# Attention kernel with a tile router: squares, router scores and values move to ScalarE, and batch 0's scores go ahead of batch 1's preparation

### What does this kernel compute?

```python
x = x + attn(layernorm(x))
x = x + ffn(layernorm(x))

def attn(x):                       # per batch
    q, k, v = split(x @ w_qkv.T)   # 16 heads of 8
    q, k = rope(rms_norm(q) * q_w), rope(rms_norm(k) * k_w)
    a = softmax(causal(q @ k.T * 8 ** -0.5))
    return (a @ v) @ w_proj.T

def ffn(x):                        # per token: one of 64 tiles
    cluster = argmax(calibrate(x @ cluster_sigs.T))       # of 8
    tile = argmax(calibrate(x @ sigs.T) in cluster)       # of 8
    comp = tanh(gelu(x @ w1 + b1) @ w2 + b2)              # two numbers
    mag = relu(comp @ spline_w1[tile] + spline_b1[tile]) @ spline_w2[tile] + spline_b2[tile]
    return layernorm(x + mag * directions[tile] * scale) * gamma + beta
```

### What does the change do?

- ScalarE, which copies the projected q and k out of PSUM, also squares them from PSUM into sq; VectorE's squaring and its semaphore go. ScalarE writes the values straight into vaug, which gets three buffers and another layout (wproj's rows and the normalisation follow it); GpSimd's move_values and values go.
- ScalarE copies the router's scores (s = 14); VectorE did (s = 13). norm2 writes xf directly, and GpSimd's copy from xf1 goes.
- In the prologue batch 1 is projected and copied ahead of batch 0's transposes. The transposes and splits of q and k of batch 1 move behind the first slots of batch 0 (first_body). Batch 2's work in body 0 moves by some slots. The masks that only the other branch uses are apart from the others.
- In the branch that runs scores use 48 rows of a stack where they used 51. The memsets of stk and stq go.

```diff
@@ PE @@
-                                         stk[64 * hh:64 * hh + SROWS, j, gg, kb * P:(kb + 1) * P],
-                                         stq[64 * hh:64 * hh + SROWS, j, gg, kb * P:T], start=(n == 0), stop=False)
+                                         stk[64 * hh:64 * hh + depth, j, gg, kb * P:(kb + 1) * P],
+                                         stq[64 * hh:64 * hh + depth, j, gg, kb * P:T], start=(n == 0), stop=False)
...
-                    pe.wait_ge(v_ready, n + 1)
+                    pe.wait_ge(z_copied, max(b + 1, 2) * TT)
...
-                                           vaug[:, kb, 4 * j + c, :],
+                                           vaug[:, b % 3, kb, at:at + VW],
...
             norm_transposed(1)
+            for t in range(TT):
+                project(1, t)
             qk_transposed(0, 0)
             qk_transposed(0, 1)
-            for t in range(TT):
-                project(1, t)
-            qk_transposed(1, 0)
-            qk_transposed(1, 1)
...
+            def first_body(exact):
+
+                for s in range(NQ * SLOTS):
+                    j = s // SLOTS
+                    bb, jj = (0, j + 1) if j < NQ - 1 else (1, 0)
...
+                    scores(bb, jj, s % SLOTS, exact)
+                    if s % SLOTS > 0:
+                        attend(0, j, (0, 2, 1, 3)[s % SLOTS - 1])
+                    if s in (1, 2):
+                        qk_transposed(1, s - 1)
+                    if s == 4:
+                        norm_transposed(2)
+                    if s in (6, 8, 10, 12):
+                        project(2, (s - 6) // 2)
+                    if s == 14:
+                        pair_transposed(0, 0, rest_done, 4)
+                    if s in (17, 19):
+                        qk_transposed(2, (s - 17) // 2)
@@ ACT @@
                 if t == 0 and later(i, 1):
                     act.wait_ge(zn_done, i)
-                    act.wait_ge(v_moved, i)
+                    act.wait_ge(qkr_done, i)
+                if t == 0 and i >= 3:
+                    act.wait_ge(pv_done, (i - 2) * NQ)
                 bank = projection_bank(i, t)
                 nc.scalar.activation(zqk[:, t, :], bank[:, 0:2 * D], ACT.Copy)
-                nc.scalar.activation(vtok[:, 0, t, :], bank[:, 2 * D:3 * D], ACT.Copy).then_inc(z_copied, 1)
+                nc.scalar.activation(sq[:, t, :], bank[:, 0:2 * D], ACT.Square)
+                v = vaug[:, i % 3, t, 0:8 * VP].rearrange("p (m i w) -> p m i w", i=2, w=2 * HV)[:, :, :, 0:HD]
+                nc.scalar.activation(v, bank[:, 2 * D:3 * D].rearrange("p (m i d) -> p m i d", i=2, d=HD), ACT.Copy)\
+                  .then_inc(z_copied, 1)
...
+            def copy_scores(i):
+
+                act.wait_ge(sc_done, i + 1)
...
+                nc.scalar.activation(sc[:, :, :].rearrange("p t n -> p (t n)"), psC[:, 0:TT * NSC], ACT.Copy)\
+                  .then_inc(sc_copied, 1)
...
                         if s == 14:
+                            copy_scores(b - 1)
                             gate_exp(b - 1, 0)
...
             norm_heads(0)
+            for t in range(TT):
+                copy_projected(1, t)
             first_parts(0, 0)
             first_parts(0, 1)
-            for t in range(TT):
-                copy_projected(1, t)
             norm_heads(1)
-            norm1(2)
-            first_parts(1, 0)
-            first_parts(1, 1)
@@ DVE @@
                 dve.wait_ge(z_copied, i * TT + (2 * a + 2))
-                if later(i, 1):
-                    dve.wait_ge(ss_done, 2 * i + (a - 1))
-                ncv.tensor_tensor(sq[:, ts, :], zqk[:, ts, :], zqk[:, ts, :], ALU.mult).then_inc(sq_done, 1)
-                dve.wait_ge(sq_done, 2 * i + (a + 1))
...
+            def first_body(exact):
+
+                for s in range(NQ * SLOTS):
...
+                    if s == 1:
+                        norm1(2)
+                    if s == 2:
+                        split(1, 0)
+                    if s == 3:
+                        split(1, 1)
+                        prepare_signatures()
+                    if s == 5:
+                        copy_norm(2)
+                        norm1_stats(3)
+                    if s == 8:
+                        head_sums(2, 0)
+                    if s == 10:
+                        copy_pair(0, 0)
+                        norm1(3)
...
             norm1_stats(0)
             norm1(0)
+            prepare_masks(0)
             copy_norm(0)
             norm1_stats(1)
             prepare_rotation()
-            prepare_gates()
+            norm1(1)
             head_sums(0, 0)
             head_sums(0, 1)
-            norm1(1)
+            copy_norm(1)
             head_norm(0)
             rotate_cos(0)
-            copy_norm(1)
+            prepare_masks(1)
             rotate_sum(0)
+            prepare_gates()
             split(0, 0)
             split(0, 1)
-            prepare_masks()
             head_sums(1, 0)
             head_sums(1, 1)
+            prepare_exact_masks()
             head_norm(1)
             rotate_cos(1)
             norm1_stats(2)
             rotate_sum(1)
-            split(1, 0)
-            split(1, 1)
-            norm1(2)
-            prepare_signatures()
@@ POOL @@
-            ncg.memset(stk[:, :, :, :], 1.0)
-            ncg.memset(stq[:, :, :, :], 0.0)
             ncg.memset(vaug[:, :, :, :], 0.0).then_inc(zeros_ready, 1)
...
-            def values(b, j):
...
-            def move_values(i):
...
-            def store_xf(i):
```

More of the change, by code:

```diff
@@ L54 @@
 VW = 32
-HW = VW // 2
+HV = HD + 1
+VP = 4 * HV
+VN = 8 * VP + VW - VP + HV
 NP2 = NQ // 2
@@ L160, in build @@
         stk = sb("stk", [P, NQ, 2, T], BF16)
-        vaug = sb("vaug", [P, TT, H, VW])
+        vaug = sb("vaug", [P, 3, TT, VN])
         pt = sb("pt", [P, 2, SLOTS * SW])
         oT = sb("oT", [P, 2, T])
-        rec = sb("rec", [P, TT, 8])
+        rec = sb("rec", [P, 4 * TT, 2])
         on = sb("on", [P, TT, D])
@@ L260, in over_batches, with later_batches @@
             for b in range(B):
+                body(b)
+        def later_batches(eng, body):
+            for b in range(1, B):
                 body(b)
@@ L304, in _ @@
             sp.dma_start(sig[:, :], sig_d).then_inc(w_in, 16)
-            sp.dma_start(wproj[:, :], wproj_d).then_inc(w_in, 16)
+            for u in range(8):
+                src = 64 * (u % NP2) + 16 * (u // NP2)
+                sp.dma_start(wproj[16 * u:16 * u + 16, :], wproj_d[src:src + 16, :]).then_inc(w_in, 16)
             sp.dma_start(wsc[:, NCL + NTILE:NSC], cw1_d).then_inc(w_in, 16)
@@ L424, in scores @@
             def scores(b, j, s, exact):
+                depth = SROWS if exact else ROWS
                 g = b * (NQ * SLOTS) + (j * SLOTS + s)
@@ L490, in router_transposed @@
             def router_transposed(i, free, value):
-                pe.wait_ge(xf1_ready, i + 1)
+                pe.wait_ge(xf_ready, i + 1)
                 pe.wait_ge(free, value)
-                transposes(psC, [xf1[:, t, :] for t in range(TT)]).then_inc(xt_done, 1)
+                transposes(psC, [xf[:, i, t, :] for t in range(TT)]).then_inc(xt_done, 1)
             def router_scores(i):
@@ L584, in _ @@
             pe.wait_ge(const_in, 16)
-            pe.wait_ge(w_in, 7 * 16)
+            pe.wait_ge(w_in, 14 * 16)
             norm_transposed(0)
@@ L589, in _ @@
             norm_transposed(1)
+            for t in range(TT):
+                project(1, t)
             qk_transposed(0, 0)
             qk_transposed(0, 1)
-            for t in range(TT):
-                project(1, t)
-            qk_transposed(1, 0)
-            qk_transposed(1, 1)
-            pe.wait_ge(masks_ready, 1)
+            pe.wait_ge(masks_ready, 2)
             pe.wait_ge(rest_done, 2)
             pe.wait_ge(zeros_ready, 2)
+            def first_body(exact):
+                for s in range(NQ * SLOTS):
+                    j = s // SLOTS
+                    bb, jj = (0, j + 1) if j < NQ - 1 else (1, 0)
+                    if exact and s % SLOTS == 0:
+                        maxima(bb, jj)
+                    scores(bb, jj, s % SLOTS, exact)
[11 more added lines that the diff above has]
+                        qk_transposed(2, (s - 17) // 2)
             def main(exact):
                 if exact:
+                    pe.wait_ge(exact_ready, 1)
+                    pe.wait_ge(ones_in, 16 * 16)
                     maxima(0, 0)
@@ L604, in main @@
                     scores(0, 0, s, exact)
-                over_batches(pe, lambda b: body(b, exact))
+                first_body(exact)
+                later_batches(pe, lambda b: body(b, exact))
             either(pe, main)
@@ L672, in copy_router @@
                 nc.scalar.activation(turned[:, :], psC[:, :], ACT.Copy).then_inc(xfT_done, 1)
+            def copy_scores(i):
+                act.wait_ge(sc_done, i + 1)
+                if later(i, 1):
+                    act.wait_ge(hid_ready, i)
```

(142 more changed lines are left out.)

27 lines of the change are left out of this document (11 added, 16 removed).

### Where does the old version spend its time?

One profiled execution on the slowest core, in us unless ns is written; L12 is line 12 of the kernel. 1 busy time (PEld: TensorE's weight loads), 2 busy tenths in 40 slices (PEclk: granted clock), 3 DMA queues, 4 the chain that ended last, 5 costly groups with the idle time before them and its releaser, 6 DMA issues.

```text
span 402.6 us, 6754 instructions
## 1 busy us (share of the span) xinstructions
PE 270.1 (67%) x2352; PEld 121.2 (30%) x2352; DVE 304.2 (76%) x893; ACT 231.6 (58%) x369; POOL 162.7 (40%) x167
## 2 busy tenths in 40 slices
PE   0543289889869987996998799777968854060110
PEld 0231123234323443443434344332423333040000
DVE  5768752754887788888788868888269588989987
ACT  1312178857856876786787578786686653024000
POOL 9133410330356154235516414494134550736540
PEclk9956559989998999999999899988889895555555
DMA  7206451224105312511521331162100000000311
GB/s 204 83 1 199 117 196 46 79 86 153 52 29 186 90 41 75 163 42 40 197 79 41 123 113 45 36 197 80 39 2 1 2 0 2 0 1 0 104 53 53
DMA packets 33833, 30.66 MB, mean 76 GB/s; under 512 B 3456, under 2 KB 31744, under 8 KB 33792
## 3 DMA queue, kind: packets, MB, share of 16 engines
q1 hardware_dynamic: 33792, 30.15, 24.6%
HBM read 15.46 MB, written 14.68 MB: 75 GB/s over the span
## 4 chain that ended last, share of the span: by engine, by line
DVE 42%; PE 28%; issue 12%; POOL 9%; ACT 7%; DMA 1%; DVEq 0%; SPq 0%; POOLq 0%; ACTq 0%
PE psO L466 8%; PE psS L435 4%; PE psA L386 4%; PE psC L368 3%; ACT pt L663 3%; PE psA L368 3%; POOL sq L1380 2%; POOL line L1414 2%; DVE cell L1096 2%; PE psC L486 2%; DVE zn L965 2%; DVE rest L987 2%; DVE xn L931 2%; DVE sq L947 2%; DVE cell L1093 2%
## 5 line engine op out<-in xcount | busy, mean ns | idle before, releaser
L663 ACT ACTIVATE pt<-psS 128x1024 f32<-128x1024 f32 x160 | 160.0, 1023 | 36.4 <-PE psS L449 34.9
L466 PE MATMUL psO<-pt,vaug 128*32 128x512 f32 (+3 forms) x1024 | 101.7, 473 | 0.0
L435 PE MATMUL psS<-stq,stk 51*128 51x256 bf16 (+3 forms) x512 | 69.1, 317 | 12.8 <-ACT pt L663 9.4
L449 PE MATMUL psS<-sooner_b,later_b 64*128 64x256 bf16 (+1 forms) x320 | 45.6, 263 | 0.0
L435 PEld LDWEIGHTS psS<-stq,stk 51*128 51x128 bf16 x512 | 21.0, 96 | 69.4 <-issue 41.2
L1380 POOL TENSOR_TENSOR sq<-zn,swt 128x512 f32<-128x512 f32 x16 | 24.9, 1573 | 41.2 <-DVE zn L965 41.2
L1388 POOL TENSOR_TENSOR parts<-rest,parts 128x512 bf16<-128x512 f32 x16 | 18.5, 1159 | 42.0 <-DVE parts L991 42.0
L1434 POOL TENSOR_TENSOR xf<-xf,const 128x512 f32<-128x512 f32 x8 | 8.4, 1054 | 53.5 <-DVE xf L1060 53.5
L466 PEld LDWEIGHTS psO<-pt,vaug 128*32 128x32 f32 x1024 | 20.8, 110 | 27.3 <-issue 26.9
L368 PE MATMUL psA<-const,qkr 128*128 128x128 f32 x52 | 9.5, 311 | 28.1 <-DVE qkr L979 14.8
L1398 POOL TENSOR_TENSOR vaug<-vtok,const 128x128 f32<-128x128 f32 x32 | 15.0, 471 | 29.4 <-PE psO L466 29.4
(11 more groups left out here) (172 smaller groups left out, 570.2 us busy)
## 6 DMA issues: line engine op xcount, KB each, us to landing
stacks<-parts SPq DMA_DIRECT2D x16, 384.0 KB, 2.6
stq<-stacks SPq DMA_DIRECT2D x64, 96.0 KB, 2.3
stk<-stacks SPq DMA_DIRECT2D x64, 96.0 KB, 2.3
stacks<-parts SPq DMA_DIRECT2D x16, 256.0 KB, 3.0
xs<-x SPq DMA_DIRECT2D x8, 256.0 KB, 4.3
stacks<-parts SPq DMA_DIRECT2D x16, 128.0 KB, 2.9
out<-xs SPq DMA_DIRECT2D x8, 256.0 KB, 2.5
wqkv<-w_qkv_t SPq DMA_DIRECT2D x1, 192.0 KB, 4.4
```

What stands on the lines that cost most here:

```text
L435: nc.tensor.matmul(bank[:, at:at + T - kb * P], stk[64 * hh:64 * hh + SROWS, j, gg, kb * P:(kb + 1) * P], stq[64 * hh:64 * hh + SROWS, j, ...
L449: ins = nc.tensor.matmul(out, later_b[rows, :], sooner_b[rows, :].unsqueeze(1).broadcast_to([64] + shape), start=False, stop=True)
L466: ins = nc.tensor.matmul(psO[32 * c:32 * c + VW, m % 2, kb * P:T], vaug[:, kb, 4 * j + c, :], pt[:, j % 2, u * SW + off:u * SW + off + T - ...
L663: nc.scalar.activation(pt[:, j % 2, s * SW:(s + 1) * SW], psS[:, (j * SLOTS + s) % 2, :], ACT.Exp).then_inc(exp_done, 1)
```

### What were the times without the change?

| what | us |
|---|---|
| median of three runs | 404.64 |
| profiled execution, span | 402.6 |
| TensorE (PE) busy, whole span | 270.1 (67%) |
| VectorE (DVE) busy | 304.2 (76%) |
| ScalarE (ACT) busy | 231.6 (58%) |
| GpSimd (POOL) busy | 162.7 (40%) |
| 75 to 115 us: PE, DVE, ACT, POOL busy of 40 | 34.4, 26.2, 29.4, 14.6 |
| 155 to 195 us: PE, DVE, ACT, POOL busy of 40 | 34.5, 33.1, 29.0, 17.2 |
| 345 to 403 us: PE, DVE, ACT, POOL busy of 58 | 9.5, 50.3, 9.1, 25.1 |
| first scores begin, last exponential begins | 50.2, 323.5 |
| one ScalarE copy of values (128x128, line 648) | 0.27 |
| one VectorE copy of router scores (line 1069) in the tail | 0.59 |

### Faster or slower?

New time over old: 1.0268, so slower.

The changed kernel took 415.68 us (median of four runs, 410.7 to 421.6), the kernel before 403.86 us. The ratio is 1.0268, with a 95% interval of 1.0178 to 1.0358: slower by about 2.7% (the medians are 11.8 us apart).

The account below looks back on a forecast made before the run. The prediction took a VectorE, GpSimd and ScalarE chain to set the scores' start, and TensorE, busy 34 of 40 us, with its waits to bound the slots. 404.6 - 7 - 6 - 2 = 389.6, say 389 us, range 381 to 397.

Parts of the forecast that it names:

- The way to a slower kernel: Slots: squares and score copy between ScalarE's exponentials cost 2 us times 8 batches, giving 414 us; slower by over 1%: 0.02.
- ScalarE gains 2 us per batch, in its idle time: Slots: ScalarE's added 2 us per batch fall in idle time, part of which was waiting for TensorE anyway (24.5 us).
- half of TensorE's wait for VectorE's rest: Slots, 80 to 300 us: with VectorE relieved, half of TensorE's 13.2 us wait comes back, 6 us.
- The prologue: Before batch 0's scores: the stack lands near 43 us, so scores begin about 7 us earlier, of 9 us to gain.
- VectorE's chain ahead of the first part of the split: Prologue: VectorE's chain ahead of ScalarE's first part for batch 0 becomes about 1 us shorter.
- The 7 us carry through: First slots: TensorE is nearly full there, so the prologue's 7 us lead persists.
- The tail: End of the kernel, bounded by VectorE: the score copy changes engine and one GpSimd copy goes, gaining 2 us.

### Why was the prediction wrong?

The kernel was forecast at 389 us, with a chance of 0.93 for faster, and it came out at 415.7 us, 2.7% slower than before. The way to a slower kernel that the prediction named with 414 us, squares and the score copy between exponentials on ScalarE, was the right one, and a slower kernel had been given a chance of 0.02. That its 414 us lie so near 415.7 is in part luck: it put 2 us on every batch, squares and copy together, and kept 7 us won in the prologue, of which nothing was left.

**The main cause: the copy of the router's scores moved to ScalarE, behind the exponential of slot 14.** Copied by VectorE again, in slot 13, with everything else changed, the kernel took 403.6 us (ratio to the kernel before 0.998, 0.994 to 1.002), 12 us less than the 415.7 us of the whole change. ScalarE works in program order, and the copy stands behind that exponential, which starts at 185.73 us in one batch of the profile. The scores were ready at 183.3 us and were copied at 186.6. Only then could TensorE overwrite the bank with the transposes of the attention's output (oT), before which it stood idle for 1.31 us; with the copy on VectorE it waited 0.34 us in that batch. Whether ScalarE could have made the copy without this cost one slot earlier was not tried. What follows in that batch is one chain: VectorE's normalisation, its gates, the choice of a cluster and the first half of the next split, then TensorE's transposes. The Trainium skill says, in "TensorE: Matmul & The Clock Gate", section "Architectural detail: the array is 16× 32×32, not 1× 128×128", that ScalarE and VectorE are strict FIFO; the trace agrees, with the copy starting at 186.63 us, as the exponential of 185.73 us (1.02 us long) ends.

The direct part of these 12 us is about 6 us. It is read from two traces with few falls of the clock, one of the changed kernel with TensorE's later wait, for VectorE's split, filled by spare transposes, one with the copy on VectorE: over the five exponentials around these transposes they differ by 0.9, 1.0, 1.3 and 1.3 us in four batches and by at most 0.2 us either way in two others, and behind the last exponential by 1.6 us. The other half of the 12 us is not assigned. The clock could hold much of it: by the mean granted clock of each run TensorE stood at 1.2 GHz for 136 to 160 us in the four runs of the whole change, 150 on the mean, and for 124 to 148 us in the ten with the copy on VectorE, 131 on the mean. Eight equal products took 1.94 us at 1.2 GHz and 1.06 at 2.4, so an estimate from these rows gives the 19 us more at most 9 us. Against it stands that filling TensorE's wait for VectorE's split lowered that mean to 135 us and left the median at 415.1 us. The two traces just compared, with 31 us each at 1.2 GHz between 60 us and the last exponential, are 9.9 us apart; what the direct part leaves of this, 3.8 us, lies in other stretches, much of it where one of the two has a fall of the clock and the other has none. How much of the open half is the clock stays open.

**The step that failed: "ScalarE gains 2 us per batch, in its idle time".** ScalarE was busy 29 of 40 us, and the prediction read the other 11 as room. The price of work there was put at nothing. The largest part of its idle time is the wait for the next scores (24.5 of 56 us between 80 and 300 us), and an operation that TensorE needs, placed behind an exponential, has to wait for that exponential (1.02 us) and then takes its own 0.52 us. The share of busy time did not show it. The row that would have shown that TensorE waits for this copy is the first of these, from the kernel before, 80 to 300 us:

```profile
PE psC L368 <- DVE sc L1069: 5.6, 4, 1.9
...
DVE sc L1069 <- PE psC L500: 5.0, 1, 5.0
...
DVE rec L1034 <- PE psC L368: 6.8, 6, 2.7
...
DVE rest L987 <- ACT parts L656: 8.7, 7, 2.6
...
DVE sq L947 <- ACT vtok L648: 3.8, 5, 0.8
DVE lnrb L908 <- ACT lnrb L627: 1.6, 2, 1.0
```

TensorE waited 5.6 us in four batches for VectorE's sc. The change turned it into 7.8 us in six waits for ScalarE's sc; with the copy left on the relieved VectorE it was 2.0 us in four.

**The second step that failed: half of TensorE's wait for VectorE's rest (the second part of the split of q and k), 6 us, comes back.** Between 80 and 300 us it went from 13.2 to 11.2 us, and with the score copy alone put back it was 13.2 us again. VectorE was relieved of 20 us over the whole span, but its order is fixed, and much of the saved time became waiting for ScalarE before it reached this stretch: its waits for the first part of the split, for the copied projections and for a norm's logarithm and exponential were 8.7, 3.8 and 1.6 us in the kernel before and 10.6, 5.6 and 5.7 us in the changed one, 7.8 us more, and with the score copy put back nearly the same. The stretch ahead of TensorE's wait then starts with a reciprocal that needs the transposes of oT. VectorE's wait there grew from 6.8 to 19.3 us in the changed kernel, but that is the score copy's doing and not the relief's: with the copy put back it was 7.3 us, and in the kernel before VectorE had waited a further 5.0 us in front of its own copy of the scores. The relief had one real effect, which the score copy's move then hid: with that copy back on VectorE the five exponentials around these transposes took 8.3 to 8.4 us in most batches, where they took 9.2 us before the change and 9.3 us after it.

**The prologue was forecast at 7 us and gave 5.7 at the first exponential**, 51.0 to 45.3 us. The squares stood in that chain: with them back on VectorE the first exponential started at 42.9 us. Here the mechanism was right, and the size nearly so. One term was off: VectorE's chain ahead of the first part of the split, taken as 1 us shorter, ended 0.4 us later than before (27.45 against 27.05 us).

**"The 7 us carry through" failed.** By the first exponential of the next batch (number 20 of ScalarE's 160) both kernels stood at 76.6 us. The preparation of batch 1 did not vanish, it moved into batch 0's slots. The chain of waits of the changed kernel, 56 to 63 us, shows it:

```profile
56.43 0.61 ACT parts L691
57.06 0.70 DVE rest L1063
57.79 0.43 DVE parts L1067
...
58.45 1.09 DVE sg L910
...
61.91 0.70 DVE xnT L1019
62.65 1.65 PE psA L392 x2
```

VectorE splits batch 1 and prepares the signatures, 4.8 us in a row from 57.06 us, before it copies xnT, and TensorE waits 2.0 us for that copy. Then ScalarE's longer copies of batch 2 follow. With the old order of the prologue and of batch 0 the kernel took 414.5 us, no different, and stood at exponential 20 at 74.8 us, though its first began at 48.7: the early start was worth nothing.

**Without the score copy's move the change gains nothing either.** The kernel with only that copy put back took 403.6 us, where 15 us less than the kernel before had been forecast. So the copy explains why the change is slower, and not why it is no faster. That kernel's trace led the one before by 5.6 us at the first exponential, by 1.6 us at exponential 20, by 3.5 us at exponential 140 and by 0.5 us at the last; 2.8 us of the last loss are the collision told below.

**The squares cost less.** With them on VectorE the median was 412.1 us, with an interval (1.008 to 1.026 of the kernel before) that overlaps that of the whole change (1.018 to 1.036), so their part is not clear of the noise. In the traces they cost 2.4 us ahead of the first exponential and 0.5 us in one stretch of five exponentials of most batches (8.7 against 8.2 us).

**GpSimd's removed copy cost 2.8 us once, which no step had seen.** In the kernel before, its copy of xf waited 7.1 us for VectorE in batch 7's slots and so held back the operations behind it. Without it they started at once and fell on VectorE's choice of a tile. There two operations of VectorE took 1.98 and 1.42 us instead of 0.39 and 0.19; with one wait that held GpSimd back again they took 0.39 and 0.19, and these five slots 10.7 us instead of 13.5. The kernel's 411.2 us against 415.7 points the same way, but their intervals overlap; the 2.8 us rest on the traces. The Trainium skill says in "SBUF — State Buffer", section "SBUF: two separate sides", that a VectorE instruction with two inputs in SBUF and a GpSimd instruction that reads SBUF contend for a shared pair of ports, which the first holds for the whole instruction while the other "fully blocks". The trace agrees: VectorE's operation of 1.98 us, a product of two SBUF tiles, starts at 320.45 and ends at 322.43 us, 0.25 us after GpSimd's operation of 320.12 us has ended at 322.18.

**The tail was forecast 2 us shorter and came out 1.3 us longer** (79.0 to 80.3 us behind the last exponential). The score copy is what lengthened it: with it back on VectorE the tail took 78.7 us, 0.3 us less than before the change and not 2.

### What carries over to other kernels?

An engine with a quarter of its time idle can still be the wrong place for an operation: ask what stands in front of it in that engine's queue, and who waits for its result. Work taken from an engine gains only up to the next point where that engine waits for another; look at that wait before counting the relief. And when an operation goes from a queue, look at what then starts sooner behind it, and on whose port it falls.

### What was not expected of the hardware?

The clock of TensorE can fall at the same place in batch after batch. In the profiled execution of the changed kernel it stood at 1.2 GHz for 6.8 us from 120.7, 158.2, 195.8 and 233.3 us, each time 0.4 to 0.6 us before the end of a wait of 2.4 to 3.1 us for VectorE's split, and these batches took 36.9 to 37.6 us. In the kernel before, waits of 2.55 us at the same point in two batches (from 153.7 and 188.3 us) were followed by no fall, and those took 34.6 us. Four executions of the changed kernel differed by up to 2.7% (410.7 to 421.6 us), so a single profile is not enough to tell such kernels apart. What decides whether a wait is followed by a fall was not settled.
